# Graph network with four layers: the lookup of target ids split between two phases

## The chip, the cores and the metric

The kernel runs on one core of one Trainium2 chip. The metric is device time in microseconds (us), from the launch's first to its last work on the core; lower is better. The engines carry their short names: PE is the matrix engine, DVE the vector engine, ACT the scalar engine, POOL the general engine that here only issues indirect gathers and scatters, SP the queue that issues plain transfers.

## The reference, cut to what matters

The input is x (100000 rows of 128 floats), 25000 edges as two id arrays `src` and `dst` (sorted by `dst` on input), and one weight for each edge. Four graph layers follow one another, each added to x. The first one is all that the change comes near to:

```python
h = jnp.maximum(_layernorm(x, axis=-1), 0.0)
h = jax.ops.segment_sum(h[src], dst, num_segments=N)      # sum over the edges into each dst
h = jax.nn.relu(h @ W.T + b)
x = x + batch_norm(h)
```

Layers 3 and 4 sum over edges grouped by `src` instead, so they need, for every edge in the order of sources, the id of its target: `dst[edge_no]`.

## The kernel before, in words

Edges are laid out as 128 partitions by T = 196 columns; a tile is one column (128 edges), a group G = 7 tiles, and NG = 28 groups make the whole. The work is a row of phases. Between two of them `end_phase` clears semaphores and sets a barrier over all engines, so that a phase costs what its last engine costs.

- `sort_edges` sorts the edge numbers once by `dst` and once by `src`, on DVE. POOL gathers the first 16 groups of x rows beside it.
- `index_edges` and `load_weights` share one phase. DVE derives the index tables. POOL gathers the last 12 groups of rows (`late_rows`, the class `EdgeRows`), and ACT stores each into the table `wide_rows` in device memory and waits for the last store. SP writes zeros into a table (`more_zeros`, 36 transfers), waits for them, and then loads the weights, the eight blocks `mix` last. At the end of its index work DVE and PE make the lookup described below; behind it on both engines come the few products and copies of `load_weights`.
- `sum_source_rows` is the next phase, the first layer's sum. For each group POOL gathers 7 tiles of rows from `wide_rows` into one of four slots (L793, called from the phase's `body`, which waits until the slot is free: row made into h, stored, ids taken). DVE takes the ids out (L901, L902), makes layer-norm statistics (L808 to L826), ACT applies them with a ReLU (L880), and DVE adds each row to the running sum of the row before it (L913): 7 instructions, each waiting for the one before. DVE's order is: normalise group g, then sum group g - 1. I call that a turn. ACT copies sums out (L888). PE does nothing here. DVE's code is one unrolled body of four groups and a hardware loop for the other 24.
- `transform_sums0` multiplies the sums with the layer's weights and scatters them; later phases follow. `transform_sums0` is the first reader of the looked-up ids (L1164), near its end.

The lookup. `ids` holds `dst` as 128 by 196. For each edge in source order the edge number is split into a low part (7 bits, `line_low`, one row for each tile) and a high part (`high`). A round handles FOUND_TILES = 4 tiles; there are FOUND_ROUNDS = 49. In a round

- PE spreads the low parts of four tiles over the partitions (`spread_line`, four products, L1875),
- DVE compares them with the partition's number and has a 0/1 matrix `picks` for the four tiles (L624),
- PE multiplies, for each tile, its 128 by 128 part of `picks` with `parts`, three bf16 byte planes of the ids (three products of 196 columns, L679), into one of two banks `candidates`,
- DVE picks the column that equals `high` and adds up (L619, a scalar_tensor_tensor with an accumulator, listed with its DVE_READ_ACCUMULATOR), one instruction for each tile: this is `choose`.

PE may fill a bank of `candidates` only when DVE's `choose` of two tiles before is done. In before, all rounds run one after another: picks of round r, then the four `choose` of round r - 1. At the end the found ids are cast to `dst_idx` (L629), and the weights' first DVE instruction follows (L756).

The later class `Join` is a lookup of the same build (picks at L996, choose at L1007) with the same widths on DVE. In the phase `dense_pass` its DVE instructions are put between links of a chain of 128x128 scalar_tensor_tensor (L1357), each after a link is issued and before the wait for it.

## Time and profile before

| | us |
|---|---|
| median of 3 runs | 3415.19 (3413.93 to 3415.51) |
| the profiled execution, its own time | 3417.05 |
| its span (first to last instruction) | 3415.3 |
| DVE busy | 2460.9 |
| POOL busy | 2138.4 |
| PE busy | 1691.5 |

Busy shares are averages over phases with different limits. The phases that matter here, by the trace's clock: index and weights from about 180 to 343, the first layer's sum from 346 to 607, its transform from 608 to about 920.

### The profile page before, as it was taken

The page shows a single profiled execution, that of the slowest core. Times are in us where ns is not written, and L with a number is a line of the kernel's source. Part 1 is how long each engine was busy: PE and PEld are TensorE (multiplying, and loading weights), DVE is VectorE, ACT ScalarE, POOL GpSimd, SP SyncE. Part 2 cuts the span into 40 slices and gives each one's busy share as a digit, 9 for nine tenths or more (in the row PEclk, how much of TensorE's full clock was granted, in tenths as well). Part 3 has the DMA queues.
Part 4 walks back from the last instruction along what each step waited for, and adds up shares of the span by engine and source line. Part 5 has one row for each costly group of instructions (what it writes and reads, how often), then busy time and mean ns, then how long its engine had stood idle before and what let it go on. Part 6 is the DMA issues. An engine that isn't in the chain of part 4 may idle for free. (4 is left out here: it accounts for less than half of the span.)

```text
span 3415.3 us, 32598 instructions
## 1 busy us (share of the span) xinstructions
PE 1691.5 (50%) x7891; PEld 1167.2 (34%) x7891; DVE 2460.9 (72%) x7059; ACT 1119.9 (33%) x2188; POOL 2138.4 (63%) x1991
## 2 busy tenths in 40 slices
PE   0136000666462004766400554299828788885763
PEld 0024000555331004666400222166514444444653
DVE  6769677555499677999799887466648888884442
ACT  0000344222121005777311111234327778782000
POOL 6763777577666776666000677677367777750776
PEclk9999555788676556887655666555558878786555
DMA  8393344011278755444183322244354444430332
GB/s 348 124 362 102 93 107 104 27 40 38 75 259 282 265 181 157 145 144 144 71 290 125 89 88 83 62 154 148 109 108 110 110 112 124 110 85 26 100 96 70
DMA packets 169844, 449.73 MB, mean 132 GB/s; under 512 B 41713, under 2 KB 71926, under 8 KB 169699
## 3 DMA queue, kind: packets, MB, share of 16 engines
q1 hardware_dynamic: 94264, 259.32, 22.6%
q0 software_dynamic: 62720, 124.22, 14.4%
q10 hardware_dynamic: 12714, 64.64, 4.8%
q8 instruction: 45, 0.74, 0.1%
q14 instruction: 101, 0.82, 0.1%
HBM read 220.85 MB, written 231.72 MB: 133 GB/s over the span
## 5 line engine op out<-in xcount | busy, mean ns | idle before, releaser
L801 POOL DMA_INDIRECT out_x<-f_row,tail_idx x392 | 414.7, 1058 | 487.4 <-DVE f_row L1845 264.6
L793 POOL DMA_INDIRECT dense_xd<-in_x,dst_idx x196 | 253.0, 1291 | 109.4 <-issue 59.6
L793 POOL DMA_INDIRECT at_hg<-h_table,src_idx x196 | 225.7, 1152 | 132.7 <-ACT at_h L1552 71.2
L2283 PE MATMUL kan_val<-kan_cube,w_kan 128*128 128x512 f32 (+1 forms) x672 | 282.9, 581 | 16.4 <-DVE kan_cube L2170 16.3
L801 POOL DMA_INDIRECT h_table<-t_d,tail_idx x196 | 226.9, 1158 | 74.3 <-issue 57.2
L2096 POOL DMA_INDIRECT kan_hd<-d_rows,place_dst x196 | 221.7, 1131 | 60.0 <-issue 60.0
L793 POOL DMA_INDIRECT l_got<-wide_rows,edge_no x196 | 185.9, 949 | 115.3 <-issue 59.4
L793 POOL DMA_INDIRECT kan_ys<-out_x,src_idx x196 | 218.6, 1115 | 59.7 <-issue 59.4
L793 POOL DMA_INDIRECT l_yd<-out_x,dst_idx x196 | 192.4, 981 | 69.7 <-issue 59.4
L2283 PEld LDWEIGHTS kan_val<-kan_cube,w_kan 128*128 128x128 f32 x672 | 138.8, 209 | 171.2 <-issue 98.9
L961 PE MATMUL f_join_candidates<-tail_steps,f_join_marks 128*128 128x393 bf16 x336 | 119.9, 504 | 141.4 <-DVE f_join_rows L1007 141.1
L1595 PE MATMUL at_turned<-ident,at_h 128*128 128x128 f32 x196 | 28.6, 288 | 279.5 <-ACT at_h L1552 279.5
L1875 PE MATMUL f_share<-weight_rows,ident 98*128 98x128 f32 x392 | 125.5, 466 | 78.1 <-DVE f_ut L2475 70.2
L880 ACT ACTIVATE l_h<-l_got,l_shift,l_rstd 128x128 f32<-128x128 f32 x196 | 78.4, 480 | 218.2 <-DVE l_h L913 143.0
L1266 DVE TENSOR_TENSOR bulk_rows<-bulk_rows,base_rows 128x1792 f32<-128x1792 f32 (+1 forms) x56 | 112.9, 2017 | 48.9 <-DMA bulk_rows<-in_x 46.9
L793 POOL DMA_INDIRECT early_rows<-in_x,edge_src x112 | 113.0, 1009 | 50.7 <-issue 33.8
L1875 PEld LDWEIGHTS f_share<-weight_rows,ident 98*128 98x128 f32 x392 | 102.8, 321 | 98.2 <-DVE f_ut L2475 80.3
L1065 PE MATMUL t_carry<-rows,before 128*128 128x128 f32 x2 | 0.8, 488 | 269.8 <-PEq L240 269.8
L2170 DVE TENSOR_TENSOR kan_cube<-kan_cube,kan_near_act 128x896 f32<-128x896 f32 x84 | 89.2, 1089 | 49.6 <-ACT kan_cube L2229 49.6
L988 ACT ACTIVATE f_join_rows<-f_join_candidates 128x197 f32<-128x197 f32 x112 | 37.5, 335 | 254.3 <-PE f_join_candidates L961 253.4
L1595 PEld LDWEIGHTS at_turned<-ident,at_h 128*128 128x128 f32 x196 | 21.7, 145 | 284.9 <-ACT at_h L1552 284.9
L1081 PE MATMUL t_z<-w,t_uts 128*128 128x128 f32 x392 | 75.0, 367 | 81.2 <-DVE t_d L1150 71.2
(443 smaller groups left out, 5789.0 us busy)
## 6 DMA issues: line engine op xcount, KB each, us to landing
bulk_rows<-in_x SPq DMA_DIRECT2D x55, 896.0 KB, 5.9
out_x<-bulk_rows ACTq DMA_DIRECT2D x55, 896.0 KB, 4.6
h_table<-more_zeros SPq DMA_DIRECT2D x36, 704.0 KB
h_table<-table_zeros SPq DMA_DIRECT2D x35, 704.0 KB
x_src<-l_got SPq DMA_DIRECT2D x28, 448.0 KB, 3.1
x_dst<-dense_xd SPq DMA_DIRECT2D x28, 448.0 KB, 3.6
at_xs<-x_src SPq DMA_DIRECT2D x28, 448.0 KB, 3.5
at_xd<-x_dst SPq DMA_DIRECT2D x28, 448.0 KB, 3.5
```

Source lines behind the costliest of these rows:

```text
L793: pool.indirect_dma_start(out[:, k, :], None, table, bass.IndirectOffsetOnAxis(ap=idx[:, t:t + 1], axis=0)).then_inc(sem, 16)
L801: pool.indirect_dma_start(table, bass.IndirectOffsetOnAxis(ap=idx[:, t:t + 1], axis=0), rows[:, k, :], None, bounds_check=N - 1, oob_is_er ...
L880: ins = nc.scalar.activation(h[slot % 2][:, k, :], got[slot][:, k, 0:D], ACT.Relu, bias=shift[slot % 2][:, k, :], scale=rstd[slot % 2][:, ...
L961: last = matmul(self.candidates[j % 2][:, 0:COLUMNS], self.picks[n % 2][:, k * P:(k + 1) * P], m.tail_steps[:, part, :], start=part == 0, ...
L988: self.nc.scalar.activation(self.kept[:, k, :], self.candidates[j % 2][:, 0:1 + T], ACT.Copy).then_inc(self.s_kept, 1)
L1081: ins = nc.tensor.matmul(z[:, k * D:(k + 1) * D], uts[slot][:, k * D:(k + 1) * D], m.w0[:, :], start=True, stop=True)
L1266: self.nc.vector.tensor_tensor(rows, rows, self.m.base[:, :, :].to_broadcast([P, count, D]), ALU.add).then_inc(self.s_sum, 1)
L1595: ins = nc.tensor.transpose(turned_of[1 - side][:, k * D:(k + 1) * D], h[:, side * G + k, :], m.ident[:, :])
L1875: return pe_matmul(out, ones_of[0:TH, q:q + 1].to_broadcast([TH, P]), rows[:, b, :], start=True, stop=True)
L2096: pool.indirect_dma_start(hd[slot][:, k, :], None, m.d2_rows, bass.IndirectOffsetOnAxis(ap=m.place_dst[:, t:t + 1], axis=0)).then_inc(s_hd ...
L2170: v.tensor_tensor(cube[n][:, :], cube[n][:, :], source[:, :], ALU.mult).then_inc(s_cube, 1)
L2283: ins = nc.tensor.matmul(val_rows[slot][:, a:b], m.w_kan[:, n, :], part[:, a:b], start=n == 0, stop=n == parts - 1)
```

## The change

The constant `FOUND_EARLY` = 28 splits the 49 rounds. Rounds 0 to 27 stay in the index phase, ahead of `load_weights`; rounds 28 to 48 (21 of them) are made in `sum_source_rows`. The tables that the lookup reads move into a scope that outlives the index phase. In `sum_source_rows` PE runs `look_up` by itself; DVE makes `pick(g)` at the start of turn g, and the four `choose` of round g inside the sum of group g, each behind one of the first four links. DVE's loop over groups is unrolled whole. The cast to `dst_idx` moves to the end of that phase.

```diff
+FOUND_EARLY = 28
...
+class Targets:
+    def __init__(self, nc, m, ctx, rounds, name, spread=None):
+        ...
+    def look_up(self, pe):
+        m, matmul = self.m, self.nc.tensor.matmul
+
+        def look(n):
+            pe.wait_ge(self.s_picks, n + 1)
+            for k in range(FOUND_TILES):
+                j = n * FOUND_TILES + k
+                if j >= 2:
+                    pe.wait_ge(self.s_found, j - 1)
+                for part in range(3):
+                    last = matmul(self.candidates[j % 2][:, 0:T], self.picks[n % 2][:, k * P:(k + 1) * P], m.id_parts[:, part, :],
+                                  start=part == 0, stop=part == 2)
+                last.then_inc(self.s_candidates, 1)
+
+        for n, r in enumerate(self.rounds):
+            if n >= 2:
+                pe.wait_ge(self.s_picks, n - 1)
+            for k in range(FOUND_TILES):
+                last = spread_line(matmul, self.spread[n % 2][:, k * P:(k + 1) * P], m, m.edge_low, m.ident_half, r * FOUND_TILES + k)
+            last.then_inc(self.s_low, 1)
+            if n >= 1:
+                look(n - 1)
+        look(len(self.rounds) - 1)
+
+    def pick(self, dve, n):
+        if n < len(self.rounds):
+            dve.wait_ge(self.s_low, n + 1)
+            self.nc.vector.tensor_scalar(self.picks[n % 2][:, :], self.spread[n % 2], self.m.number[:, 0:1], None,
+                                         ALU.is_equal).then_inc(self.s_picks, 1)
+
+    def choose(self, dve, n, k):
+        if n not in range(len(self.rounds)):
+            return
+        j, t = n * FOUND_TILES + k, self.rounds[n] * FOUND_TILES + k
+        dve.wait_ge(self.s_candidates, j + 1)
+        if n >= 1:
+            dve.wait_ge(self.s_found, j - FOUND_TILES + 1)
+        self.nc.vector.scalar_tensor_tensor(self.chosen[k][:, :], self.m.numbers[:, :], self.m.edge_high[:, t:t + 1], self.candidates[j % 2][:, 0:T],
+                                            ALU.is_equal, ALU.mult, accum_out=self.m.found[:, t:t + 1]).then_inc(self.s_found, 1)
...
 def sum_source_rows(nc, m, x):
...
+        targets = Targets(nc, m, ctx, range(FOUND_EARLY, FOUND_ROUNDS), "late_")
...
+        @block.tensor
+        def _(pe):
+            targets.look_up(pe)
...
             def normalise(i, slot):
                 g = i * DEEP + slot
+                targets.pick(dve, g)
                 dve.wait_ge(s_got[slot], i * (16 * G) + 16 * G)
...
                     if k == 0 and is_first(g):
+                        targets.choose(dve, g, 0)
                         continue
...
                     if k < G - 1:
-                        steps.link(ins)
+                        steps.inc(ins)
+                        if k < FOUND_TILES:
+                            targets.choose(dve, g, k)
+                        steps.wait()
...
-            turns(dve, body, steps, DEEP * (3 * G + 10), count=FOURS)
+            every_turn(body, FOURS)
             sums(NG - 1, DEEP - 1)
+            targets.finish(dve)
+            steps.link(v.tensor_copy(m.dst_idx[BY_SRC][:, :], m.found[:, :]))
```

## Rows read from the trace of the kernel before
**Rows 1.** Busy time by stretch (start:end, length, busy us per engine, clock, DMA).

```profile
220.00:286.00 66.00, 49.14 (x456) 32.48 (x454) 59.96 (x254) 2.51 (x16) 49.25 (x53) 1.00 0.91 335
296.00:334.00 38.00, 27.26 (x258) 17.63 (x258) 34.54 (x152) 0.00 (x0) 0.00 (x0) 1.00 0.01 1
346.00:607.00 261.00, 0.00 (x0) 0.00 (x0) 185.35 (x979) 101.25 (x224) 185.91 (x196) 0.50 0.39 99
```

**Rows 2.** Timeline (start, length, engine, line) around the index phase's end.

```profile
333.82 0.26 DVE L629 CAST dst_idx<-found 128x196 int32<-128x196 f32 x1
334.33 0.29 DVE L756 TENSOR_SCALAR a_wide<-ones,a_src 128x128 f32<-128x128 f32 x1 [0.25 <-DVE dst_idx L629]
...
342.69 0.14 DVE L786 COPY to_dst<-weight_products 128x1 f32<-128x1 f32 x1
346.32 0.94 POOL L793 DMA_INDIRECT l_got<-wide_rows,edge_no  x1 [55.83 <-PEq L831]
```

**Rows 3.** Gathers beside the lookup and beside the sum: durations ns min/median/max.

```profile
L793 POOL DMA_INDIRECT late_rows<-in_x,edge_src x84: 940/944/1182, 181.5 to 289.5; - x84
L793 POOL DMA_INDIRECT l_got<-wide_rows,edge_no x196: 938/944/1067, 346.3 to 590.7; - x196
```

**Rows 4.** Waits in the first layer's sum: engine, line, releaser, us, times, longest.

```profile
POOL l_got L793 <- issue: 59.4, 195, 0.3
...
DVE src_idx L901 <- DMA l_got<-wide_rows,edge_no: 52.7, 28, 13.5
```

**Rows 5.** Timeline of DVE in the sum phase: starts of turns 0, 1 and 27.

```profile
356.35 0.17 DVE L901 COPY src_idx<-l_got 128x7 int32<-128x7 int32 x1 [13.51 <-DMA l_got<-wide_rows,edge_no]
...
365.08 0.17 DVE L901 COPY src_idx<-l_got 128x7 int32<-128x7 int32 x1 [4.24 <-DMA l_got<-wide_rows,edge_no]
...
593.53 0.17 DVE L901 COPY src_idx<-l_got 128x7 int32 x1 [1.62 <-DMA l_got<-wide_rows,edge_no]
```

**Rows 6.** Timeline of DVE: the start of an unrolled turn, and the next.

```profile
374.03 0.17 DVE L901 COPY src_idx<-l_got 128x7 int32<-128x7 int32 x1 [2.25 <-DMA l_got<-wide_rows,edge_no]
...
382.73 0.17 DVE L901 COPY src_idx<-l_got 128x7 int32<-128x7 int32 x1 [1.53 <-DMA l_got<-wide_rows,edge_no]
```

**Rows 7.** Timeline of DVE: the start of a turn in the hardware loop, and the next.

```profile
488.34 0.17 DVE L901 COPY src_idx<-l_got 128x7 int32 x1 [1.26 <-DMA l_got<-wide_rows,edge_no]
...
496.92 0.17 DVE L901 COPY src_idx<-l_got 128x7 int32 x1 [1.10 <-DMA l_got<-wide_rows,edge_no]
```

**Rows 8.** The lookup's picks: durations ns min/median/max, first and last start.

```profile
L624 DVE TENSOR_SCALAR picks<-index_tiles,number x49: 740/747/751, 220.2 to 329.4; 128x512 bf16<-128x512 f32 x49
```

**Rows 9.** Timeline of ACT's and SP's queues near 290.

```profile
281.49 3.56 SPq L734 DMA_DIRECT2D mix<-in_rel_msg  x8
292.06 0.33 ACTq L270 DMA_DIRECT2D wide_rows<-late_rows  x1
```

**Rows 10.** Busy time by stretch, behind that last store.

```profile
294.00:296.00 2.00, 1.65 (x16) 1.07 (x16) 1.81 (x8) 0.00 (x0) 0.00 (x0) 1.00 0.05 12
```

**Rows 11.** Waits of SP's queue: engine, line, releaser, us, times, longest.

```profile
SPq L2487 <- DMA mix<-in_rel_msg: 1.7, 1, 1.7
```

**Rows 12.** Timeline of DVE in the dense pass: a lookup between links of a chain.

```profile
999.26 0.75 DVE L996 TENSOR_SCALAR dense_join_marks<-dense_join_spread,row_key 128x512 bf16<-128x512 f32 x1
999.92 0.73 DVE L1357 SCALAR_TENSOR_TENSOR rows<-rows,same 128x128 f32<-128x128 f32 x2
1000.57 0.41 DVE L1007 SCALAR_TENSOR_TENSOR dense_join_rows<-dense_join_rows,dst_key,dense_join_candidates 128x196 f32<-128x196 f32 x1
...
1000.91 0.74 DVE L1357 SCALAR_TENSOR_TENSOR rows<-rows,same 128x128 f32<-128x128 f32 x2
1001.56 0.41 DVE L1007 SCALAR_TENSOR_TENSOR dense_join_rows<-dense_join_rows,dst_key,dense_join_candidates 128x196 f32<-128x196 f32 x1
```

**Rows 13.** Timeline of DVE in the lookup's second round: first and third choose.

```profile
224.54 0.41 DVE L619 SCALAR_TENSOR_TENSOR chosen<-numbers,high,candidates 128x196 f32<-128x196 f32 x1
...
225.72 0.42 DVE L619 SCALAR_TENSOR_TENSOR chosen<-numbers,high,candidates 128x196 f32<-128x196 f32 x1 [0.43 <-PE candidates L679]
```

More of the change, by code:

```diff
@@ L449, in _, with sb, psum, finish @@
                 at = (at + (7 if k > 8 else k)) % 2
+class Targets:
+    def __init__(self, nc, m, ctx, rounds, name, spread=None):
+        def sb(nm, shape, dt=F32):
+            return ctx.enter_context(nc.sbuf_tensor(name + nm, shape, dt))
+        def psum(nm):
+            return ctx.enter_context(nc.psum_tensor(name + nm, [P, 512], F32))
+        self.nc, self.m, self.rounds = nc, m, rounds
+        self.spread = spread or [psum(f"spread{i}")[:, :] for i in (0, 1)]
+        self.candidates = [psum(f"candidates{i}") for i in (0, 1)]
+        self.picks = [sb(f"picks{i}", [P, FOUND_TILES * P], BF16) for i in (0, 1)]
+        self.chosen = [sb(f"chosen{i}", [P, T]) for i in range(FOUND_TILES)]
+        self.s_low, self.s_picks, self.s_candidates, self.s_found = (
+            m.sem(name + n) for n in ("low_spread", "picks_made", "candidates", "found"))
+    def look_up(self, pe):
[33 more added lines that the diff above has]
+                                            ALU.is_equal, ALU.mult, accum_out=self.m.found[:, t:t + 1]).then_inc(self.s_found, 1)
+    def finish(self, dve):
+        dve.wait_ge(self.s_found, len(self.rounds) * FOUND_TILES)
@@ L611, in _ @@
         dve.wait_ge(s_numbers, 2)
-        def choose(r):
-            for k in range(FOUND_TILES):
-                t = r * FOUND_TILES + k
-                dve.wait_ge(s_candidates, t + 1)
-                if t >= FOUND_TILES:
-                    dve.wait_ge(s_found, t - FOUND_TILES + 1)
-                v.scalar_tensor_tensor(chosen[k][:, :], numbers[:, :], high[:, t:t + 1], candidates[t % 2][:, 0:T], ALU.is_equal, ALU.mult,
-                                       accum_out=found[:, t:t + 1]).then_inc(s_found, 1)
-        for r in range(FOUND_ROUNDS):
-            dve.wait_ge(s_low, r + 1)
-            v.tensor_scalar(picks[r % 2][:, :], tiles[:, r % 2, :], number[:, 0:1], None, ALU.is_equal).then_inc(s_picks, 1)
-            if r >= 1:
-                choose(r - 1)
-        choose(FOUND_ROUNDS - 1)
-        dve.wait_ge(s_found, T)
-        steps.link(v.tensor_copy(m.dst_idx[BY_SRC][:, :], found[:, :]))
     @block.scalar
@@ L670, in _, with find_targets @@
         last.then_inc(s_dinv_tile, 1)
-        def look_up(r):
-            pe.wait_ge(s_picks, r + 1)
-            for k in range(FOUND_TILES):
-                t = r * FOUND_TILES + k
-                if t >= 2:
-                    pe.wait_ge(s_found, t - 1)
-                for n in range(3):
-                    last = nc.tensor.matmul(candidates[t % 2][:, 0:T], picks[r % 2][:, k * P:(k + 1) * P], parts[:, n, :],
-                                            start=n == 0, stop=n == 2)
-                last.then_inc(s_candidates, 1)
-        pe.wait_ge(s_parts, 1)
-        for r in range(FOUND_ROUNDS):
-            if r >= 2:
-                pe.wait_ge(s_picks, r - 1)
-            for k in range(FOUND_TILES):
-                last = spread_line(nc.tensor.matmul, tiles[:, r % 2, k * P:(k + 1) * P], m, line_low, m.ident_half, r * FOUND_TILES + k)
-            last.then_inc(s_low, 1)
-            if r >= 1:
-                look_up(r - 1)
-        look_up(FOUND_ROUNDS - 1)
+    return s_parts, tiles
+def find_targets(nc, m, ctx, block, s_parts, tiles):
+    targets = Targets(nc, m, ctx, range(0, FOUND_EARLY), "early_", [tiles[:, i, :] for i in (0, 1)])
+    @block.tensor
+    def _(pe):
+        pe.wait_ge(s_parts, 1)
+        targets.look_up(pe)
+    @block.vector
+    def _(dve):
+        for n in range(FOUND_EARLY + 1):
+            targets.pick(dve, n)
+            for k in range(FOUND_TILES):
+                targets.choose(dve, n - 1, k)
+        targets.finish(dve)
 def load_weights(nc, m, w, ctx, block):
@@ L925, in body @@
                         sums(i * DEEP + (slot - 1), (slot - 1) % DEEP)
-            turns(dve, body, steps, DEEP * (3 * G + 10), count=FOURS)
+            every_turn(body, FOURS)
             sums(NG - 1, DEEP - 1)
+            targets.finish(dve)
+            steps.link(v.tensor_copy(m.dst_idx[BY_SRC][:, :], m.found[:, :]))
 class Join:
@@ L2486, in build @@
         m.end_phase()
+        m.begin_targets()
         with ExitStack() as phase, nc.Block() as block:
-            index_edges(nc, m, x, dst_columns, phase, block)
+            s_parts, tiles = index_edges(nc, m, x, dst_columns, phase, block)
+            find_targets(nc, m, phase, block, s_parts, tiles)
             load_weights(nc, m, w, phase, block)
```

22 lines of the change are left out of this document (14 added, 8 removed).

## The prediction

> **What bounds the kernel now.** I read the busy time by stretches first, then the timelines at the ends of two phases, then the waits inside the second. In [rows 1] the first two stretches are both the lookup. From 220 to 286 POOL is busy 49 us beside it (the gathers by source) and the transfer engines at 0.91; from 296 to 334 POOL and ACT show 0 and the transfers 0.01, while DVE has 34.5 of 38 us. The last gather by source starts at 289.5 [rows 3]. So the lookup holds the index phase open alone. [Rows 2] say the same by order: the lookup's closing cast comes at 333.82, the weights' DVE work runs from 334.33 to 342.83 (342.69 + 0.14), and the next phase's first gather at 346.32 stands behind a 55.83 us wait of POOL. That is a barrier of 3.49 us behind DVE's end.
>
> The next phase is bound otherwise. In [rows 1], from 346 to 607, DVE and POOL both show 185 us busy and PE nothing. In [rows 4] POOL's only repeated idle time is 59.4 us of "issue", 0.3 us ahead of each of 195 gathers: it never waits for a free slot. DVE waits 28 times for a gather's rows, 52.7 us in all. POOL sets the pace: the turns begin at 356.35 and, 27 turns later, at 593.53 [rows 5], 8.78 us each. A DVE turn is shorter: unrolled, 382.73 - 374.03 - 1.53 idle = 7.17 us [rows 6]; in the loop 496.92 - 488.34 - 1.10 = 7.48 us [rows 7]. So 1.3 to 1.6 us of each turn is free on DVE.
>
> **What is removed in the index phase.** Picks start at 220.2 first and 329.4 last, 48 spacings [rows 8]: 2.275 us a round. 21 rounds fewer: 47.8 us. The cast goes too: from 333.82 to 334.33 is 0.5 us with its wait, of which about 0.1 for the last choose stays, so 0.4. DVE would end at 342.83 - 47.8 - 0.4 = 294.6.
>
> What is late next? ACT waits for its last store. It is issued at 292.06 [rows 9], and from 294 to 296 the transfers are down to 0.05, 12 GB/s [rows 10]: it lands at 294.3 to 295. The last weights, the `mix` blocks, are issued from 281.49 to 285.05 [rows 9], and SP waits 1.7 us for them [rows 11]: they are there at 286.8, 0.7 us behind DVE's new need of a_wide (334.33 - 48.2 = 286.1), and PE needs them only after that. If the inputs that a_wide waits for were as late as these, DVE would end 0.7 later, at 295.3. So the phase ends between 294.6 and 295.3, and I take 295.0; DVE, ACT and SP finish nearly together. Gain: 342.8 - 295.0 = **47.8 us**. The barrier stays at 3.5.
>
> **What is added in the sum phase.** PE is free there, so its 21 x 16 products cost nothing by themselves. On DVE each of 21 turns has one pick and four choose more.
>
> - Pick: it stands at a turn's start, in front of the wait for rows. In [rows 12] the instruction behind such a pick starts 0.66 us after it (999.26 to 999.92). Lower bound 0.66, upper 0.75 (its length). I take 0.66.
> - Choose: the dense pass does just this, a choose issued behind a link of a 128x128 chain. Choose to choose is 0.99 us (1000.57 to 1001.56) with two links in between; a link is 0.38 (two links show as 0.73, of which the last is 0.35 long) [rows 12]. 0.99 - 0.76 = 0.23 us: part of the choose lies in the time that the next link waits for anyway. Lower bound 0.23. Upper bound 0.50, its whole 0.41 and 0.08 for the accumulator, as if nothing overlapped. I take 0.23, the row of the same form.
> - Turn: 7.17 + 0.66 + 4 x 0.23 = **8.75 us**, against the gathers' 8.78. The unrolled base is right as the loop goes.
>
> A choose waits for its candidates, and behind it on DVE stand the links of the sum, behind these ACT's next group. The third choose of a round needs the bank that the first one freed. In the changed order first and third are two links and two choose apart, 2 x (0.38 + 0.23) = 1.22 us. In the lookup's second round, before it has found its pace, that loop took 1.18 us (224.54 to 225.72) [rows 13]. From 346 to 607 the granted clock is 0.50 [rows 1], PE's 1.2 GHz, and a mostly idle PE will leave it there. I take 1.18 as the figure at the low clock, and then the wait is nothing. If the low clock made it 0.1 longer, it would be 0.1 a round. PE's spreads for the next pick come after the fourth tile's products, beside the last three links. I count 0 for them.
>
> How much longer could a turn get before it shows? Rows of the last group are there 247.2 us after the first gather (593.53 - 346.32). DVE is at its first loaded turn 18.76 us after it, makes 21 loaded and then 5 free turns: 18.76 + 21 T + 5 x 7.17 = 247.2 gives T = **9.17 us**. Up to that all lag is made good in the turns without lookup. My 8.75 leaves 0.4. The worst bounds together, 7.48 + 0.75 + 4 x 0.50 = 10.2, would make 21 x (10.2 - 9.17) = 22 us; there POOL also begins to wait for slots, since its ring is four groups deep, but DVE's sum of turns still gives the end. I take 0 and keep 22 for the range.
>
> The phase's tail behind the last rows at 593.53 [rows 5] loses about 0.2, an estimate from the 0.3 between the two kinds of turn; the cast (0.26) lies beside ACT's last copy of a group. Later phases read the ids much later and start 48 us earlier as a whole.
>
> **A rule that speaks against it.** A choose behind a link costs 0.23 us in [rows 12], less than the 0.34 that it takes from its start to the next instruction's (1000.57 to 1000.91). The Trainium skill, "VectorE: DVE Perf Modes", section "The DRAIN you can't avoid", says that a semaphore between two vector instructions costs nothing extra, so that nothing is to be filled behind a link. By that rule the turn would be 7.17 + 0.66 + 4 x 0.34 = 9.19, right at the limit, and the sum the same within 1 us; it takes the margin away, and with 0.25 us of the loop's extra it would be the first rival below.
>
> **Sum.** -47.8 + 0 - 0.2, and 0.4 back for ends that no row fixes: -47.6. Against the profiled execution, 3417.05 (its span 3415.3 and 1.75 around it): 3369.4. That execution lay 1.86 above the median of the runs, so against 3415.19: **3367.6 us**, 1.4% faster.
>
> **Rivals.**
> 1. DVE becomes the bound of the sum phase. A turn of 9.4 (choose at its full 0.34, 0.25 of extra per turn) gives +5, 3373; the worst bounds give 3390. For it: only 0.4 us of margin. Against: the dense pass's row.
> 2. Gathers suffer. POOL's issue could be held while DVE makes a pick: 21 x 0.75 = 15.7 us on the engine that sets the pace, 3383. Against: the gathers beside 28 rounds of lookup have a median of 944 ns, as those of the sum phase [rows 3]. The Trainium skill, "SBUF — State Buffer", section "Who interferes with whom", names tensor_scalar among the instructions that can shut POOL out of the port by which it writes descriptors; a pick is one, and its price would be this one.
> 3. The change doesn't do what it says: the index phase stays open for a store or the weights. If something landed as late as 306, the gain would be 37, 3378. Against: [rows 10].
> 4. Slower than before. The lookup's two engines wait for each other inside the sum's chain: every choose waits out PE's whole loop, 1.18 us [rows 13], instead of finding its bank ready. T = 7.17 + 0.66 + 4 x (0.34 + 1.18) = 13.9, which is 21 x 4.7 = 99 us over the limit, and 51 net: 3466. It decides from T = 9.17 + 47.6/21 = 11.4, a mean wait of 0.67 per choose. Against: two banks, and the first two tiles of a round have a whole turn of lead.
>
> **How the numbers follow.** Forecast 0.77, rival 1 0.14, rival 2 0.03, rival 3 0.03, rival 4 0.02, nothing gained for a cause not seen 0.01. The forecast's own range is 3365 to 3370. The range, 3363 to 3384, takes in most of rivals 1 to 3 and leaves out the worst bounds. About 0.2%, 7 us, can be told from no change: faster 0.96, within 0.015, slower 0.025.
>
> **What would show it.** Right: the first gather of the sum phase at 298 to 299; DVE still waiting for rows, by some tenths, in turns 2 to 21 and by 1.6 in the last; a pick followed 0.66 later, a choose adding 0.23 to a link; the phase still 260 us. Wrong: DVE without a wait for rows and POOL idle before gathers (rival 1), gathers over 0.95 us or with more than 0.3 between (rival 2), a last wait of ACT or SP beyond 296 (rival 3), DVE idle ahead of choose with PE as releaser (rival 4).

## The result, and the profile after

The changed kernel takes 3355.52 us (median of 4 runs, 3351.96 to 3364.26), the kernel before beside it 3414.56 (3413.16 to 3415.51): ratio 0.9829, interval 0.9817 to 0.9841. That is 59.0 us less; forecast were 47.6, and the time lies 7.5 us under the low end of the range. The profiled execution after took 3351.96 us, with a span of 3350.2.

Where its 65.1 us against the profiled execution of before lie, from first instruction to first instruction of each part:

| part (us) | before | after | difference |
|---|---|---|---|
| start to the first gather of the sum phase | 346.3 | 302.1 | -44.2 |
| sum phase | 262.2 | 261.5 | -0.7 |
| transform of the first layer's sums | 315.2 | 303.5 | -11.7 |
| all that follows | 2491.6 | 2483.1 | -8.5 |

The last line is no effect of the change: over the 19 profiled executions shown here (all but one of the kernels below, named there) it lies between 2482.4 and 2495.6 us, with both ends among kernels that keep the whole lookup in its old place. Nor is the second: the sum phases of the kernels without late lookups take 262.2 to 263.1 us, of those with them 261.3 to 263.1. The first and the third are systematic, and both miss the forecast: the index phase gave 44.2 and not 47.8, and the transform, of which the prediction said only that it starts earlier, became 11.7 us shorter.

**The end of the index phase.** The timeline of the kernel after around 290 (start, length, engine, line, out<-in, idle time before and its releaser), which answers to [rows 2] and [rows 9]:

```profile
290.97 0.94 POOL L842 DMA_INDIRECT late_rows<-in_x,edge_src  x1 [0.30 <-issue]
...
293.53 0.33 ACTq L281 DMA_DIRECT2D wide_rows<-late_rows  x1
...
295.29 0.15 DVE L835 COPY to_dst<-weight_products 128x1 f32<-128x1 f32 x1
302.08 0.94 POOL L842 DMA_INDIRECT l_got<-wide_rows,edge_no  x1 [10.17 <-POOLq L251]
```

DVE ends at 295.44, where 294.6 to 295.3 was forecast. But the next gather is 6.6 us behind it, not 3.5. The record of each engine's sequencer at the barrier says who was last:

```
295.48 Vector  COMPARE_BRANCH       296.29 Scalar  DRAIN
276.67 GpSimd  DRAIN, until 298.85  298.89 GpSimd  EVENT_SEMAPHORE
299.07 Sync    first of the semaphore clears, until 301.2
```

DVE has left its block at 295.48 and ACT, whose last store has landed, at 296.29. GpSimd reports only at 298.89, 6.98 us after its last gather ended (290.97 + 0.94 = 291.91). What lies in between is its DRAIN, recorded until 298.85. In the kernel before the same 7 us passed beside DVE's last 21 rounds, and no row showed them. But its trace does show them elsewhere: at the end of the phase whose last gather goes into `dense_xd` that gather ends at 1272.53 and GpSimd reports at 1279.50, 6.97 us later.

**The sum phase.** Timeline of DVE in the kernel after, two starts of turns with lookup and what stands between; it answers to [rows 6] and [rows 12]:

```profile
418.29 0.75 DVE L508 TENSOR_SCALAR late_picks<-late_spread,number 128x512 bf16<-128x512 f32 x1
418.96 0.28 DVE L956 COPY src_idx<-l_got 128x7 int32<-128x7 int32 x1
...
423.46 0.34 DVE L969 SCALAR_TENSOR_TENSOR l_h<-l_h,l_same 128x128 f32<-128x128 f32 x1
423.72 0.41 DVE L518 SCALAR_TENSOR_TENSOR late_chosen<-numbers,edge_high,late_candidates 128x196 f32<-128x196 f32 x1
424.06 0.35 DVE L969 SCALAR_TENSOR_TENSOR l_h<-l_h,l_same 128x128 f32<-128x128 f32 x1
...
427.69 0.28 DVE L956 COPY src_idx<-l_got 128x7 int32<-128x7 int32 x1
```

From turn to turn 427.69 - 418.96 = 8.73 us (forecast 8.75). A pick is followed 0.67 us later (0.66). Link to link with a choose between is 0.60 us, against the 0.38 of a bare link in [rows 12]: the choose adds 0.22 (0.23). No choose has idle time in front.

Its waits, which answer to [rows 4] (engine, tile, line, releaser: us, times, longest):

```profile
PE late_candidates L491 <- DVE late_chosen L518: 144.7, 21, 21.7
...
POOL l_got L842 <- issue: 59.1, 194, 0.3
...
DVE src_idx L956 <- DMA l_got<-wide_rows,edge_no: 22.6, 9, 9.2
POOL l_got L842 <- POOLq L251: 10.2, 1, 10.2
```

The gathers still follow each other after 0.3 us of issue. DVE's wait for rows went from 52.7 us in 28 turns to 22.6 in 9: the lookup was put into that idle time. PE waits for DVE and not the other way round.

**The transform.** Busy time by stretch over the whole phase, before and then after (stretch, length, busy us of PE, PEld, DVE, ACT, POOL, clock, transfers, GB/s):

```profile
608.50:923.70 315.20, 206.07 (x1383) 159.95 (x1383) 167.01 (x177) 75.23 (x85) 227.30 (x198) 0.81 0.11 36
```

```profile
563.60:867.20 303.60, 202.63 (x1384) 156.04 (x1384) 166.51 (x177) 75.70 (x85) 215.56 (x198) 0.82 0.12 37
```

The same 198 POOL instructions are busy 11.7 us less, and that is the whole difference of the phase. They are the scatters of the transformed rows, 196 of them. How one of them becomes longer is to be seen in the timeline of the kernel before (DVE and POOL alone):

```profile
752.83 1.09 DVE L1143 TENSOR_TENSOR t_tmp<-t_z,b 128x896 f32<-128x896 f32 x1 [1.00 <-PE t_z L1081]
753.27 0.98 POOL L801 DMA_INDIRECT h_table<-t_d,tail_idx  x1 [0.30 <-issue]
753.95 1.09 DVE L1144 SCALAR_TENSOR_TENSOR t_tmp<-t_tmp,rb 128x896 f32<-128x896 f32 x1
754.56 1.33 POOL L801 DMA_INDIRECT h_table<-t_d,tail_idx  x1 [0.30 <-issue]
756.20 0.98 POOL L801 DMA_INDIRECT h_table<-t_d,tail_idx  x1 [0.30 <-issue]
757.40 1.09 DVE L1150 TENSOR_TENSOR t_d<-t_tmp,tail 128x896 f32<-128x896 f32 x1 [2.36 <-DMA h_table<-t_d,tail_idx]
757.49 1.87 POOL L801 DMA_INDIRECT h_table<-t_d,tail_idx  x1 [0.30 <-issue]
```

A scatter alone takes 0.98 us. The one at 754.56 starts inside a DVE instruction that reads two SBUF tiles (`t_tmp` and `rb`) and ends 0.85 us after that instruction has ended (753.95 + 1.09 = 755.04; 754.56 + 1.33 = 755.89). All 51 scatters over 1.2 us in the kernel before, and all 33 in the kernel after, end 0.85 to 0.87 us after the end of the DVE instruction inside which they start. The one at 753.27 starts inside a DVE instruction too, but one of its inputs (`t_z`) comes from PSUM: of 16 such in the kernel before none is longer. Of the 27 that start inside the instruction behind it 25 take over 1.0 us; the other two start 0.005 us behind its start and 0.08 us ahead of its end.

The last pair is the one that matters. `t_d` starts 0.09 us ahead of a scatter, and the scatter takes 1.87.

Summed over the phase, scatters are lengthened by 34.5 us before and by 22.7 after (what those over 1.0 us take beyond 0.98). By the DVE instruction: the one that reads `t_tmp` and `rb` 14.5 and 14.1, `t_d` 12.2 and 5.3, `t_fix` 6.4 and 2.8. So it is `t_d`, and `t_fix` behind it, that lengthen scatters by less after the change.

### The profile page after: what moved, and what is told of

Its sections match the earlier page's. It is cut to its first block and busy times, and to the rows that moved or that the text cites. A ratio compares the mean times of both kernels' runs of the same rounds, so it can differ in the third digit from the quotient of the medians.

```text
span 3350.2 us, 32059 instructions
## 1 busy us (share of the span) xinstructions
PE 1707.9 (51%) x7891; PEld 1174.1 (35%) x7891; DVE 2450.6 (73%) x7059; ACT 1120.3 (33%) x2188; POOL 2129.1 (64%) x1991
## 5 line engine op out<-in xcount | busy, mean ns | idle before, releaser
L850 POOL DMA_INDIRECT out_x<-f_row,tail_idx x392 | 416.9, 1063 | 487.0 <-DVE f_row L1906 262.9
L850 POOL DMA_INDIRECT h_table<-t_d,tail_idx x196 | 215.2, 1098 | 74.3 <-issue 55.1
L842 POOL DMA_INDIRECT early_rows<-in_x,edge_src x112 | 113.8, 1016 | 51.0 <-issue 33.9
L491 PE MATMUL late_candidates<-id_parts,late_picks 128*128 128x196 bf16 x252 | 51.6, 366 | 145.1 <-DVE late_chosen L518 144.7
L2525 DVE TENSOR_TENSOR f_row<-f_back,f_base 128x896 f32<-128x896 f32 x28 | 30.6, 1092 | 112.3 <-DMA out_x<-f_row,tail_idx 112.1
```

The costliest lines, as they stand in the source:

```text
L491: last = matmul(self.candidates[j % 2][:, 0:T], self.picks[n % 2][:, k * P:(k + 1) * P], m.id_parts[:, part, :], start=part == 0, stop=par ...
L842: pool.indirect_dma_start(out[:, k, :], None, table, bass.IndirectOffsetOnAxis(ap=idx[:, t:t + 1], axis=0)).then_inc(sem, 16)
L850: pool.indirect_dma_start(table, bass.IndirectOffsetOnAxis(ap=idx[:, t:t + 1], axis=0), rows[:, k, :], None, bounds_check=N - 1, oob_is_er ...
```

## The experiments

In the table each kernel has its profiled execution's parts, and for the transform: the time from the last completion packet of the scatters that an even group's `t_d` waits for to the start of `t_d`; how far ahead of the nearest scatter `t_d` then starts; and how many of these scatters took over 1.2 us (even groups 4 to 26). The last column has by how much the phase's 196 scatters are lengthened in all. The columns are worked out from the times in the traces.

| kernel | median us | first gather | sum | transform | landing to t_d | ahead | hit | longer by |
|---|---|---|---|---|---|---|---|---|
| before | 3414.56 | 346.3 | 262.2 | 315.2 | 0.624 | 0.078 | 12 of 12 | 34.5 |
| unroll_only | 3413.36 | 346.7 | 262.9 | 315.7 | 0.627 | 0.074 | 12 | 34.6 |
| drop21 | 3417.09 | 300.4 | 263.0 | 314.3 | 0.628 | 0.076 | 12 | 33.4 |
| before_shift115 | 3412.79 | 345.2 | 263.1 | 314.8 | 0.625 | 0.078 | 12 | 33.9 |
| before_pe2 | 3414.84 | 346.5 | 262.4 | 315.5 | 0.623 | 0.079 | 12 | 34.8 |
| before_sems2 | 3415.20 | 346.8 | 262.8 | 315.6 | 0.624 | 0.079 | 12 | 34.9 |
| before_hold_one | 3411.21 | 346.1 | 262.4 | 310.0 | 0.625 | 0.076 | 12 | 29.2 |
| before_hold128 | 3410.90 | 346.6 | 262.4 | 308.1 | 0.679 | 0.021 | 9 | 27.3 |
| before_hold_both | 3408.36 | 346.1 | 262.3 | 307.5 | 0.643 | 0.058 | 8 | 26.6 |
| before_sems4 | 3405.32 | 347.3 | 263.2 | 304.7 | 0.661 | 0.042 | 3 | 23.9 |
| twice | 3398.23 | 345.9 | 262.8 | 300.5 | 0.660 | 0.042 | 2 | 19.6 |
| after | 3355.52 | 302.1 | 261.5 | 303.5 | 0.662 | 0.041 | 4 | 22.7 |
| after_again | 3358.14 | 301.9 | 263.1 | 302.6 | 0.659 | 0.042 | 3 | 21.7 |
| after_beside | 3361.54 | 300.8 | 262.7 | 307.4 | 0.659 | 0.046 | 6 | 26.3 |
| early24 | 3354.65 | 301.3 | 261.3 | 305.9 | 0.658 | 0.043 | 5 | 25.0 |
| after_shift2 | 3356.39 | 301.1 | 261.5 | 302.4 | 0.658 | 0.043 | 4 | 21.5 |
| after_hold_both | 3354.02 | 301.3 | 261.3 | 297.5 | 0.677 | 0.025 | 1 | 16.7 |
| after_hold128 | 3352.19 | 300.7 | 261.4 | 301.5 | 0.713 | -0.013 | 1 | 20.7 |
| after_hold192 | 3357.54 | 301.0 | 262.9 | 299.4 | 0.778 | -0.073 | 0 | 18.2 |
| early24_hold192 | 3349.10 | 301.4 | 261.3 | 298.3 | 0.778 | -0.077 | 0 | 17.3 |

The transform less the last column is 280.7 to 281.2 us in all 20 kernels. So what differs between these transforms is how long their scatters are held, and nothing else by more than half a microsecond.

### First group: which edit brings what

**after_again**, the changed kernel unaltered.

> The changed kernel once more, unaltered. Theory A: the gain has three parts. The index phase gives 44 us (the first gather of the sum phase at 302 instead of 346) and the sum phase under 1 us, both the same every time; the rest, 8 to 20 us, lies behind the sum phase and differs from run to run, since the transform phase falls into one of several rhythms of DVE and POOL. Expected: 3350 to 3365 us, the first gather at 302, the turns 8.73 us, the transform phase anywhere from 285 to 300 us. Rival B: the later 20 us belong to the change as surely as the first 45; then the transform phase shows 289 us again, within 1 us.

Measured: ratio 0.9828 (0.9813 to 0.9844), transform 302.6. The short transform repeats. The expectations of this group count the phase from its first matrix product to its last scatter, which is 14.6 us less than here: 300.6 before, 288.9 after. By that count this run has 288.0, which is within 1 us of the 289 of rival B; the range of theory A holds it too.

**unroll_only**, the kernel before with the sum phase's DVE loop written out and no lookup moved:

```diff
-            turns(dve, body, steps, DEEP * (3 * G + 10), count=FOURS)
+            every_turn(body, FOURS)
```

> The kernel before with one part of the change: DVE's loop in the first layer's sum is unrolled whole, the lookup stays where it was. Theory A: the sum phase is bound by POOL's gathers, so it loses 0.2 us at its tail; nothing else but the rhythm of the transform phase can move, total 3400 to 3416. Rival C: the longer DVE code is what changes the transform phase (other points at which code is loaded); then that phase goes from 301 to 289 us here too (first matrix product to last scatter) and the total to 3402 or less.

Measured: ratio 0.9993 (0.9984 to 1.0003), transform 315.7. The unrolling brings nothing.

**drop21**, the changed kernel without the late rounds (and with the hardware loop):

```diff
-        targets = Targets(nc, m, ctx, range(FOUND_EARLY, FOUND_ROUNDS), "late_")
...
+        nc.vector.memset(m.found[:, FOUND_EARLY * FOUND_TILES:T], 0.0)
```

> The changed kernel without the 21 late rounds of the lookup: 28 rounds in the index phase, none in the sum phase, whose DVE loop is the hardware loop of before; the ids of 84 tiles are zero. It leaves out that part of the lookup. It prices the late rounds. Theory A: their DVE work is all covered, so the sum phase takes 262 us as in the kernel before and the first gather stands at 302; up to the transform phase the kernel is equal to the changed one within 1 us. Rival: the late rounds cost something in the sum phase that the total hid; then the sum phase is shorter here by 2 us or more.

Measured: the sum phase takes 263.0 us without lookup and 261.3 to 263.1 with it, so the 21 rounds are free there. The transform is 314.3: the gain in it goes away with the late rounds, though the whole of it lies in another phase. The edit takes out their four semaphores too, so this run doesn't say which of the two it was; and it leaves the ids of 84 tiles at zero. This is the kernel left out of the range of the last part above: its later parts are some 50 us longer, nearly all of it between the first gather into `l_yd` and the first into `kan_hd` (354.4 us, 298 to 304 elsewhere), and its whole time says nothing of the change.

**early24**, `FOUND_EARLY = 24`.

> The changed kernel with FOUND_EARLY = 24: 24 rounds in the index phase, 25 in the sum phase. Theory A: the index phase is held open by POOL, which closes 7 us after its last gather, and not by DVE; so DVE ends 9.1 us earlier (286.3 instead of 295.4) and the first gather of the sum phase stays at 302 within 1 us. A turn with lookup takes 8.73 us, less than the gathers' 8.78, so 25 such turns fit as 21 did and the sum phase stays at 261.5. Rival D: the index phase follows DVE or the last weights, and the first gather moves to 293 to 298.

Measured: 3354.65 us, ratio 0.9819 (0.9804 to 0.9834). Its timeline at the end of the index phase:

```profile
283.63 0.29 DVE L805 TENSOR_SCALAR a_wide<-ones,a_src 128x128 f32<-128x128 f32 x1 [6.80 <-DMA gamma_beta<-in_beta]
...
290.17 0.94 POOL L842 DMA_INDIRECT late_rows<-in_x,edge_src  x1 [0.31 <-issue]
...
292.04 0.15 DVE L835 COPY to_dst<-weight_products 128x1 f32<-128x1 f32 x1
...
301.27 0.94 POOL L842 DMA_INDIRECT l_got<-wide_rows,edge_no  x1 [10.16 <-POOLq L251]
```

DVE ends 3.25 us earlier and not 9.1 as expected: it waits 6.80 us for the weights, so moving still more rounds would not bring its end forward. The first gather comes 11.1 us behind the start of the last late one, as in the kernel after (302.08 - 290.97). GpSimd holds the end, not DVE, as expected. And 25 rounds in the sum phase leave its length where it was.

### Second group: where an instruction stands in its program

In the changed kernel and in early24 DVE stopped 0.11 us more in each turn of the transform, between two waits ahead of the odd `t_d` (0.20 us from the one to the other in place of 0.09). The packets of the instruction queue q14 have 8192 bytes each in the traces. Counted in DVE's program the two waits are instructions 1920 and 1921 of the kernel after, and 1920 is 15 times 128. The Trainium skill, "Perfetto Trace Analysis", section "The 4-stage abstract model", gives 64 bytes for an instruction, by which such a packet is 128 of them; the padded runs agree with it.

**after_shift2** and **before_shift115**, with n = 2 and n = 115:

```diff
+            for k in range(n):
+                nc.vector.memset(unused[:, k:k + 1], 0.0)
             dve.wait_ge(s_slot, 1)
```

> The changed kernel with two one-column memsets of VectorE at the very start of the sort, where VectorE waits 21 us for the keys; everything later stands two instructions further on in VectorE's program. Theory A (the gain in the transform comes from one spot of VectorE's loop there, between the wait for the scatters and the write of the t_d of odd groups: where 128 instructions make a block and a block's border falls just there, as in the three kernels with late lookups, VectorE stops 0.12 us more each turn and falls out of step with GpSimd's scatters): two instructions further the border falls behind t_tmp instead, where VectorE waits anyway; the gap between the two instructions is 0.09 us again, the transform takes 315 us and not 303, and the time is 3355.5 + 11 = 3367. Theory B (what the late lookups leave behind, a state of TensorE's clock or the semaphore numbers four higher, makes it): transform 303 us, time 3356.

> The kernel before with 115 one-column memsets of VectorE at the very start of the sort, where VectorE waits 21 us for the keys (115 of some 0.1 us fit there). The VectorE loop of the transform then stands at the same place within 128 instructions as in the changed kernel, and nothing else is changed. Theory A (place of the loop in VectorE's program): the gap ahead of the odd t_d becomes 0.20 us, the transform takes 303 us in place of 315, and the time is 3415 - 11 = 3404, with no lookup moved at all. Theory B (late lookups, semaphore numbers, TensorE's state): transform 315 us, time 3415.

Measured: half of the theory holds. Two instructions further on the stop is gone from the changed kernel (0.09 us in place of 0.20), and with 115 it appears in the kernel before (landing to odd `t_d` 0.78 us in place of 0.66), one instruction further on. But the transforms are 302.4 and 314.8. The stop is real and costs nothing here: of the scatters at the odd `t_d` of groups 3 to 25 none took over 1.2 us, with it or without. Theory A fell with both runs.

**before_hold_one** and **before_hold_both**, a memset of one column ahead of odd `t_d`, and of all:

```diff
                     dve.wait_ge(s_kept, count - 2)
+                v.memset(unused[:, 0:1], 0.0)
                 v.tensor_tensor(d[slot][:, :, :], ...
```

> The kernel before with one memset of one column ahead of the write of t_d in odd groups of the transform, behind the waits: VectorE starts it and what follows some 0.1 us later against GpSimd's scatters. Theory A (the gain is the 0.1 us of delay that takes VectorE's writes out of step with the starts of the scatters, whatever makes the delay): transform 301 to 306 us, fewer than 40 of 196 scatters over 1.2 us (51 before), time 3403 to 3407. Theory B (it hangs on something else that the late lookups bring): 315 us or 25 x 0.1 us more, time 3415 to 3418.

> As with the odd groups alone, but the memset stands ahead of t_d in all 28 groups. Theory A: at least the gain of the odd groups, transform 290 to 306 us, time 3392 to 3407; if the phase relation of both halves of a turn is only shifted as a whole, less. Theory B: 315 us and 28 x 0.1 us more, time 3418.

Measured: 310.0 and 307.5 us, times 3411.21 (ratio 0.9988, 0.9979 to 0.9998) and 3408.36 (0.9984, 0.9975 to 0.9994). Neither theory's numbers were met: the first run lies between them, the second just above A's. In the first the even `t_d` and their 12 hits are as before; scatters are lengthened less by `t_fix` (3.9 us for 6.4) and by the instruction with `rb` (12.4 for 14.5), so the hits at the even `t_d` are the largest part of the matter and not all of it. But the phase changed without late lookups here, and what was changed is only that DVE starts some hundredths of a microsecond later.

### Third group: what else the late lookups leave behind

**before_pe2**, four more waits at the head of TensorE's program, which are two more instructions in the trace; **before_sems4**, four semaphores that nobody uses; **twice**, all 49 rounds early and 21 of them once more in the sum phase:

```diff
+            for k in range(4):
+                pe.wait_ge((s_slot, s_ident)[k % 2], 1)
```

```diff
+        unused = [m.sem(f"unused{i}") for i in (0, 1, 2, 3)]
```

```diff
-    targets = Targets(nc, m, ctx, range(0, FOUND_EARLY), "early_", ...
+    targets = Targets(nc, m, ctx, range(0, FOUND_ROUNDS), "early_", ...
```

> The kernel before with two more wait instructions (both long met) at the start of TensorE's program, so that its loop of the transform stands where it stands in the changed kernel (instruction 935 and not 933). Theory C (place of TensorE's loop in its program decides in which rhythm the transform of 28 groups runs): transform near 303 us, time near 3404. Theory D (the semaphores of the transform have numbers four higher in the kernels with late lookups): 315 us and 3415. Theory E (only the late lookups themselves in the phase before bring it): 315 us and 3415.

> The kernel before with four semaphores allocated in the sum phase that nobody uses; the transform's semaphores then have the numbers of the changed kernel, and the barrier ahead of it clears 41 and not 37. Theory D (numbers): transform near 303 us, time near 3404. Theories C (place of TensorE's loop) and E (late lookups): 315 us, 3415.

> The changed kernel with all 49 rounds in the index phase, and the 21 late ones made once more in the sum phase. The first gather of the sum phase starts where it does in the kernel before, at 346 us (DVE bound again, 347 at most), the sum phase takes 261 to 263 us. Theory E (late lookups in the sum phase): transform 303 to 306 us, time 3402 to 3406. Theory D (numbers): the same 303. Theory C (place of TensorE's loop, here at instruction 1292): neither value is due; 315 us would speak against D and E. With the run with four unused semaphores D and E come apart.

Measured: before_pe2 3414.84 us, ratio 1.0 (0.999 to 1.0009), transform 315.5. before_sems4 3405.32 us, ratio 0.9973 (0.9963 to 0.9983), transform 304.7. twice 3398.23 us, transform 300.5. Four unused semaphores alone bring the gain, as theory D has it; twice, with both the higher numbers and the late lookups, gains 4 us more than its own expectation. The semaphores shift the numbers of all the transform's semaphores by four (those that the scatters' landings raise from 196 and 197 to 200 and 201), as the `late_` semaphores do. What the number changes is in the last columns of the table: the even `t_d` starts 0.66 us behind the landing and not 0.62. In the timeline of before_sems4:

```profile
736.48 0.98 POOL L801 DMA_INDIRECT h_table<-t_d,tail_idx  x1 [0.30 <-issue]
737.73 1.16 DVE L1151 TENSOR_TENSOR t_d<-t_tmp,tail 128x896 f32<-128x896 f32 x1 [3.70 <-DMA h_table<-t_d,tail_idx]
737.77 0.98 POOL L801 DMA_INDIRECT h_table<-t_d,tail_idx  x1 [0.30 <-issue]
```

and the same group in the kernel before:

```profile
735.55 0.98 POOL L801 DMA_INDIRECT h_table<-t_d,tail_idx  x1 [0.30 <-issue]
736.78 1.09 DVE L1150 TENSOR_TENSOR t_d<-t_tmp,tail 128x896 f32<-128x896 f32 x1 [2.39 <-DMA h_table<-t_d,tail_idx]
736.84 1.89 POOL L801 DMA_INDIRECT h_table<-t_d,tail_idx  x1 [0.30 <-issue]
```

0.04 us ahead of the scatter, the scatter keeps its 0.98 us and `t_d` is stretched by 0.07 (1.16 for 1.09). 0.06 ahead, `t_d` keeps its length and the scatter loses 0.91. Since a scatter lands in step with the scatters behind it, this distance is nearly the same in every group: `t_d` starts 0.054 to 0.106 us ahead in the kernel before, and all 12 are hit; in the kernel after 0.025 to 0.064, and 4 are. The border is sharp. In the 18 kernels whose even `t_d` has no memset of 128 columns in front, the 120 scatters that were hit start 0.045 us or more behind `t_d`, and the 96 others at most 0.045 behind it, or ahead of it.

The trace also says where the 0.037 us arise. In the kernel before the semaphore of the even scatters (196) is updated 0.352 us after the last completion packet, in before_sems4 (200) 0.389 us after it. From that update to the start of `t_d` it is 0.273 us in both. So the signal of the landing comes later; DVE does not react more slowly to it.

**after_hold_both**, the memset of one column in the changed kernel.

> The changed kernel with the one-column memset ahead of each t_d of the transform, as in the kernel before, where it took the transform from 315 to 307.5 us and left 41 of 196 scatters over 1.2 us in place of 51. If the memset breaks a step of VectorE against GpSimd that is still there in the changed kernel: 297 to 301 us, time 3350 to 3353. If the changed kernel is already out of that step, as 33 scatters over 1.2 us say: 301 to 306 us, time 3355 to 3359.

Measured: 3354.02 us (ratio 0.9817, 0.98 to 0.9833), transform 297.5, 1 of 12 hit. For the phase the first reading holds; the whole time is 1 us above its range.

### Fourth group: the distance by itself

**before_hold128**, **after_hold128**, **after_hold192** and **early24_hold192**: the memset ahead of even `t_d` only, of 128 or 192 columns.

```diff
+                if slot in (0,):
+                    v.memset(unused[:, 0:128], 0.0)
                 v.tensor_tensor(d[slot][:, :, :], ...
```

**before_sems2**, two unused semaphores.

> The kernel before with a memset of 128 columns ahead of the t_d of even groups only, no semaphore added. Theory F (what counts is where the even t_d starts against the scatter behind it: 0.08 us ahead in the kernel before and hit 12 of 12, 0.04 us ahead and 2 to 5 of 12 with the higher numbers): t_d of even groups starts with or behind the scatter, at most 1 of 12 is hit, transform 298 to 305 us, time 3398 to 3406. If something else of the higher numbers brings the gain: 312 to 316 us, time 3412 to 3416.

Measured: 3410.90 us (ratio 0.9985, 0.9974 to 0.9996), transform 308.1, 9 of 12 hit. The expectation was missed, and the timeline of before_hold128 shows why:

```profile
772.76 0.17 DVE L1152 MEMSET t_unused<- 128x128 f32 x1 [2.34 <-DMA h_table<-t_d,tail_idx]
772.84 1.05 DVE L1153 TENSOR_TENSOR t_d<-t_tmp,tail 128x896 f32<-128x896 f32 x1
772.86 1.89 POOL L801 DMA_INDIRECT h_table<-t_d,tail_idx  x1 [0.30 <-issue]
```

The memset starts where `t_d` started and moves it by only 0.055 us in the mean: `t_d` is still 0.02 ahead of the scatter, and now starts without delay behind the memset. There the border lies nearer: the nine hits have distances of 0.011 to 0.044 us, the three others 0.010 or less.

> The kernel before with two unused semaphores ahead of the transform and not four. If the wait for the landing grows with the semaphore's number in proportion: landing to even t_d 0.64 us, 6 to 9 of 12 hit, transform 308 to 312 us. If it goes in a step somewhere between the numbers (196 and 200 for the even scatters, 179 and 183 for VectorE's own steps): 0.62 us and 315, or 0.66 us and 303 to 306.

Measured: 3415.20 us, 315.6 us, 12 of 12, 0.624 us. With two the latency does not move at all (the even scatters' semaphore is 198, updated 0.352 us after the packet), with four it is 0.037 longer: not in proportion to the number.

> The changed kernel with the memset of 128 columns ahead of the even t_d. Theory F: the even t_d starts with or behind its scatter (mean distance from -0.08 to 0 us and not 0.04), 0 or 1 of 12 hit, the t_fix and t_u behind it stay in step too, transform 293 to 299 us, time 3345 to 3352. If the hits left in the changed kernel are others (behind t_tmp): 300 to 304 us, time 3353 to 3357.

Measured: 3352.19 us (ratio 0.9807, 0.9791 to 0.9823), transform 301.5, 1 of 12. `t_d` came out of step with the scatters as expected, but the phase is 2.5 us longer than theory F had it: 15.9 us of lengthening by the instruction behind `t_z` remain, as in the expectation's other case.

> The changed kernel with 24 rounds early and 25 late, and a memset of 192 columns ahead of the even t_d. The first gather of the sum phase stays at 301 to 302 us, since GpSimd's end holds it. Theory F: transform 293 to 299 us as with 128 columns, time 3345 to 3352; if the longer memset comes too late for the landing two groups on, 1 to 3 us more.

Measured: 3349.10 us (3347.52 to 3354.76), ratio 0.9804 (0.9788 to 0.9821), transform 298.3, 0 of 12. In its timeline `t_d` starts behind the scatter's start, and both keep their lengths:

```profile
684.70 0.22 DVE L1213 MEMSET t_unused<- 128x192 f32 x1 [3.67 <-DMA h_table<-t_d,tail_idx]
684.76 0.98 POOL L850 DMA_INDIRECT h_table<-t_d,tail_idx  x1 [0.30 <-issue]
684.84 1.05 DVE L1214 TENSOR_TENSOR t_d<-t_tmp,tail 128x896 f32<-128x896 f32 x1
```

> The changed kernel with the memset of 192 columns ahead of the even t_d and nothing else. If the distance to the scatter is the cause: 0 of 12 even t_d are hit, transform 297 to 300 us, and the time lies 4 to 6 us under that of the changed kernel beside it. If the better time with 24 early rounds came from the split: transform 297 to 300 all the same, but the time within 2 us of the changed kernel's.

> The changed kernel once more, on the same chip. Time 3353 to 3359, transform 302 to 306 us, even t_d 0.04 us ahead of the scatter behind them and 2 to 5 of 12 hit, since this hangs on the program and not on the execution.

Measured on one chip: after_hold192 3357.54 (3354.96 to 3359.0), transform 299.4, 0 of 12; after_beside 3361.54 (3355.84 to 3365.24), transform 307.4, 6 of 12. The phase gives 8.0 us, the whole 4.0, the low end of what was expected, and the two sets of runs overlap. The changed kernel itself came out 2.5 us above its expected time, with 1 hit and 1.4 us more in the transform than expected: how many groups are hit at a mean distance of 0.04 us is not fixed by the program, since the border at 0.045 lies in the midst of the 12 distances. The best measured is early24_hold192, 65 us under the kernel before and some 6 under the changed one; the intervals of the two ratios (up to 0.9821, from 0.9817) still overlap.

## Why the prediction was wrong, step by step

- **"DVE would end at 294.6", at most 295.3.** 295.44. The 2.275 us a round and the 0.4 for the cast hold; the whole kernel lay nearly 1 us later up to there (the last late gather 290.97 against 289.5 in [rows 3]).
- **"So the phase ends between 294.6 and 295.3 ... Gain: 47.8 us."** This step failed. The prediction asked what is late next and went through ACT's last store, the weights and DVE, but not POOL, because its last gather was long over. POOL's own end came 6.98 us behind that gather. Other phases of the kernel before show this time (1272.53 to 1279.50); the rows were read at the one phase end where DVE hides it. The gain is 44.2 us; the store (landed by 296.05) would have been second. early24 shows it: 3.25 us less DVE work moved nothing.
- **"Turn 8.75 us", limit 9.17, added cost 0.** 8.73 us, and the phase 261.5 for 262.2. The margin was there: with 25 loaded turns, too, the phase is 261.3. One sign was read wrongly: DVE was to wait some tenths for rows in turns 2 to 21. It waits in 9 turns only: the fourth began at 340.19, 1.7 us later than the gathers' rhythm had it, and DVE then ran turns of 8.73 us without a gap.
- **The rule that speaks against it.** The choose behind a link costs 0.22 us and not the 0.34 that follows from the Trainium skill, "VectorE: DVE Perf Modes", section "The DRAIN you can't avoid". The measurement decides: there is time to fill behind a link.
- **The two ping-pong banks at PE's low clock.** The granted clock is 0.50 in the phase, 1.2 GHz, as before, and no choose waits. Right.
- **"Later phases ... start 48 us earlier as a whole."** This is the step that put the time outside the range. The transform became 11.7 us shorter, because the late lookups' four semaphores gave its semaphores other numbers, because with these the landing of the even scatters is signalled 0.04 us later, and because with that DVE's `t_d` no longer takes the port ahead of a scatter in every second group. The prediction had put this phase's change at nothing without looking at it: nothing in [rows 1 to 13] lay in it. The range had room for mishaps of 16 us above the forecast and of 5 under it, although the price of each later phase was as unknown below as above.
- **The rivals.** DVE as bound: no. Gathers suffering: their median is 944 ns, as before. But the mechanism of rival 2 is the one that moved the time, in another phase and to the other side. The Trainium skill, "SBUF — State Buffer", section "Who interferes with whom", says that a DVE instruction with two SBUF inputs contends with a GpSimd instruction that reads SBUF, one with a single SBUF input outside the fast modes does not, and, of DVE's two-port modes, that whoever issues first gets the shared pair for the whole instruction. The traces agree with the first two: 25 of 27 scatters are lengthened inside the instruction that reads `t_tmp` and `rb`, 0 of 16 inside the one with a PSUM input. DVE, where it comes 0.045 us ahead, does keep the scatter waiting to its end (every scatter over 1.2 us ends 0.85 to 0.87 us behind it). A scatter that comes first does not keep DVE waiting for its whole 0.98 us: `t_d` is stretched by at most 0.07 us. The same section infers that `tensor_tensor` leaves the making of descriptors alone; here `t_d` and `t_fix`, both of that kind, lengthen 27 scatters in the kernel before by up to 0.91 us each, and the measurement decides. The store or weights holding the phase: no; GpSimd did. Ping-pong: no.

Of the 59.0 us: 44 in the index phase, 0 in the sum, 11 in the transform are shown by these runs; the remaining 3 to 4 are within what the last phases vary from execution to execution (13 us between the extremes), and the two other measurements of the same kernel gave 57.7 and 55.6.

What stays open: why the scatters' semaphore is updated 0.037 us later as number 200 and not as number 198. No run renumbered it alone.

## What to carry to other kernels

Before counting on the next-latest engine at a phase's end, add to the last indirect transfer of GpSimd the time that it needs to close (7 us here), even where an engine that was later hides it; the end of another phase with gathers shows it. Where one engine waits for a transfer of another and then starts an instruction that wants the same port, look at the distance between the two starts in the timeline: if it is nearly the same in every turn, hundredths of a microsecond decide over a microsecond per turn, and any edit far away can tip it. Such a phase deserves a bound of its own on both sides of the range.

## What the runs showed of the hardware

- GpSimd gives its end-of-block signal 7 us after the end of its last indirect transfer (6.98 us: 298.89 against 291.91), and its DRAIN is recorded up to there. At the end of the dense pass's gathers in the kernel before it is 6.97 us.
- An indirect scatter of 0.98 us that starts inside a DVE instruction with two SBUF inputs ends 0.85 us behind that instruction's end. The border is at 0.045 us: the 120 scatters at the even `t_d` that were hit start 0.045 us or more behind its start, the 96 others at most 0.045. With the even `t_d` 0.08 us ahead in the mean, the scatter lost in 12 of 12 groups (1.84 to 1.90 us); with 0.04 ahead in 2 to 6 of 12, and where it did not, `t_d` took 1.16 us for 1.09; with `t_d` 0.07 behind in none.
- A hardware loop of DVE stopped 0.11 us in each turn (0.36 the first time) at one place of its code; two instructions of padding ahead of it took the stop away, 115 brought it into another kernel, as a border every 128 instructions would.
- Four unused semaphores changed the time of a kernel by 0.27%. The update that signals a scatter's landing came 0.352 us after its last completion packet with semaphore 196 or 198, and 0.389 us with 200.
